# Mix stage: scale and shift moved from two GpSimd operations and a VectorE normalisation into two VectorE passes

**Trace summary.** How to read it: one execution, slowest core, us unless ns; L and a number is a source line. 1 busy time by engine, 2 the same in 40 slices (tenths; PEclk the granted TensorE clock), 3 DMA queues, 4 the chain that set the end, 5 groups by cost and what they waited for, 6 DMA issues and landing times. The chain is left out here.

```text
span 2060.9 us, 36949 instructions
## 1 busy us (share of the span) xinstructions
PE 1868.9 (91%) x13128; PEld 944.7 (46%) x13128; DVE 1709.2 (83%) x2969; ACT 1335.6 (65%) x2675; POOL 237.2 (12%) x187
## 2 busy tenths in 40 slices
PE   7844888898899999999999999999999996769998
PEld 4532333333444443444444344444434324538887
DVE  5965788898899999989999999989999604978886
ACT  3411555575677788877777887777788892226553
POOL 4720000000000000000000000000000002544442
PEclk9976789899999999999999999999999998989999
DMA  5862100000003000000200000010000004103331
GB/s 175 228 163 71 30 17 17 17 1 17 17 18 86 18 9 9 10 2 11 71 25 10 9 9 2 11 33 10 2 1 2 2 1 155 55 17 107 106 109 38
DMA packets 60924, 87.11 MB, mean 42 GB/s; under 512 B 10100, under 2 KB 34164, under 8 KB 60760
## 3 DMA queue, kind: packets, MB, share of 16 engines
q1 hardware_dynamic: 60760, 84.90, 14.2%
HBM read 58.19 MB, written 20.97 MB: 38 GB/s over the span
## 5 line engine op out<-in xcount | busy, mean ns | idle before, releaser
L941 DVE TENSOR_REDUCE mx<-banks 128x1 f32<-128x512 f32 (+3 forms) x2304 | 1311.6, 639 | 159.6 <-PE banks L847 130.3
L911 ACT ACTIVATE prob<-banks 128x512 f32<-128x512 f32 (+3 forms) x2304 | 1114.7, 595 | 354.8 <-PE banks L823 273.0
L847 PE MATMUL banks<-k_aug,q_aug 48*128 48x512 f32 (+3 forms) x2304 | 516.0, 443 | 67.7 <-POOL later_h L979 27.3
L882 PE MATMUL banks<-prob,v_all 128*17 128x512 f32 (+3 forms) x4608 | 577.0, 574 | 0.0
L823 PE MATMUL banks<-q_aug,k_aug 52*128 52x512 f32 (+3 forms) x2304 | 524.3, 452 | 44.2 <-DMA q_aug<-m_rows 40.3
L823 PEld LDWEIGHTS banks<-q_aug,k_aug 52*128 52x128 f32 x2304 | 229.2, 189 | 437.2 <-ACT prob L911 277.2
L847 PEld LDWEIGHTS banks<-k_aug,q_aug 48*128 48x128 f32 x2304 | 233.0, 190 | 320.3 <-ACT prob L911 202.4
L986 POOL CAST nm_p<-nm 128x16 fp32r<-128x16 f32 x32 | 6.8, 212 | 1468.2 <-DVE nm L947 1468.2
L882 PEld LDWEIGHTS banks<-prob,v_all 128*17 128x17 f32 x4608 | 77.5, 96 | 152.9 <-ACT prob L911 83.0
L855 PEld LDWEIGHTS banks<-id_h,later_h 64*128 64x128 f32 x1024 | 95.6, 195 | 2.8
L855 PE MATMUL banks<-id_h,later_h 64*128 64x128 f32 x1024 | 95.3, 260 | 0.0
(11 more groups left out here) (115 smaller groups left out, 1440.1 us busy)
## 6 DMA issues: line engine op xcount, KB each, us to landing
parts_scratch<-p SPq DMA_DIRECT2D x64, 256.0 KB, 4.2
w_s<-in_w SPq DMA_DIRECT2D x16, 1024.0 KB, 5.5
xs<-in_x SPq DMA_DIRECT2D x16, 512.0 KB, 4.6
k_aug<-parts_scratch SPq DMA_DIRECT2D x64, 128.0 KB, 2.7
q_aug<-parts_scratch SPq DMA_DIRECT2D x64, 128.0 KB, 2.5
cs<-in_rope SPq DMA_DIRECT2D x8, 512.0 KB, 5.8
k_aug<-parts_scratch SPq DMA_DIRECT2D x64, 64.0 KB, 2.6
q_aug<-parts_scratch SPq DMA_DIRECT2D x64, 64.0 KB, 2.6
```

The costliest lines, as they stand in the source:

```text
L847: mm = nc.tensor.matmul(bank(banks[r])[:, 0:width], q_aug[rows, n % QRING, b, t * P:(t + 1) * P], k_aug[rows, b, key_slot(n, kc)[0], 0:wid ...
L882: mm = nc.tensor.matmul(pv[32 * j:32 * j + VW, q0:CW], v_all[:, g, kb, j, :], prob[:, s % PROBS, j, q0:CW], start=(kb == 0), stop=(s == LA ...
L911: nc.scalar.activation(prob[:, s % PROBS, j, q0:CW], bank(from_bank)[:, q0:CW], ACT.Exp, scale=float(HD) ** -0.5).then_inc(act_read, 1)
L941: nc.vector.tensor_reduce(mx[:, n % QRING, r, b, t, kc:kc + 1], bank(from_bank)[:, 0:unit_width(i)], AX_X, ALU.max).then_inc(dve_read, 1)
```

**Old kernel.**

| | before |
|---|---|
| median of 3 runs | 2064.05 us (2062.23 to 2066.93) |
| the profiled execution, its own time | 2062.68 us |
| its span | 2060.9 us |
| mean granted clock of TensorE | 0.949 |
| busy PE, DVE, ACT, POOL | 1868.9 (91%), 1709.2 (83%), 1335.6 (65%), 237.2 (12%) us |
| mix: first load issued to start of the expert stage | 1709.8 to 1848.0 us of the span |

**Computes.**

```python
h = _layernorm(x, axis=-1) * (1 + ca) + sa
x = x + ga * _L0_attn_ref(h, ...)              # causal attention, 16 heads
h = _layernorm(x, axis=-1) * (1 + cb) + sb     # this line is what the change touches
x = x + gb * _L0_ffn_ref(h, ...)

# in _L0_ffn_ref, flat = h:
mu = jnp.mean(flat, axis=-1, keepdims=True)
var = jnp.mean((flat - mu) ** 2, axis=-1, keepdims=True)
xn = (flat - mu) * jax.lax.rsqrt(var + 1e-05) * ln_scale + ln_bias
x_attn = xn @ attn_w.T + attn_b + flat
xe = x_attn.reshape(2, 8, 256, 256)            # each expert gets fixed tokens
h = gelu(einsum('mend,edh->menh', xe, w1) + b1)
eo = einsum('menh,ehd->mend', h, w2) + b2
out = gelu(eo @ next_w.T + next_b)
```

**Change tried.** GpSimd's multiply and add (L1288, L1292) are gone. On VectorE the four `tensor_scalar` of `normalise(0)` are replaced by two rounds of four `scalar_tensor_tensor`: first `(x1 - mean) * row(1 + cb)`, then `(that) * rstd + row(sb)`, which writes `h2`. The first round needs only the moments, the second the inverse deviation. `h2_done` is now signalled by VectorE.

```diff
+            def scale_and_shift(i, off, src):
+                par = off % 2
+                for t in range(TILES):
+                    dve.wait_ge(mv_done[0], TILES * (i * 2 + off) + t + 1)
+                    nc.vector.scalar_tensor_tensor(out=xn[:, 0, par, t, :], in0=src(t), scalar=mv[:, 0, par, t, 0:1],
+                                                   in1=a["mod_bc"][:, 4 * D:5 * D], op0=ALU.subtract, op1=ALU.mult)\
+                        .then_inc(xn_done[0], 1)
+                dve.wait_ge(rstd_done[0], i * 2 + off + 1)
+                if off >= 2:
+                    dve.wait_ge(h2_ps, HALF * (i * 2 + off - 1))
+                for t in range(TILES):
+                    dve.wait_ge(xn_done[0], TILES * (i * 2 + off) + t + 1)
+                    mm = nc.vector.scalar_tensor_tensor(out=h2[:, par, t, :], in0=xn[:, 0, par, t, :],
+                                                        scalar=rstd[:, 0, par, t:t + 1], in1=a["mod_bc"][:, 3 * D:4 * D],
+                                                        op0=ALU.mult, op1=ALU.add)
+                mm.then_inc(h2_done, 1)
...
                 if there(i, off):
-                    if off >= 2:
-                        dve.wait_ge(scaled, i * 2 + off - 1)
-                    normalise(0, i, off, tile)
+                    scale_and_shift(i, off, tile)
...
                 pool.wait_ge(mv_done[k], TILES * (i * 2 + off + 1))
-                if off >= 2 or (k == 1 and off >= 1):
-                    pool.wait_ge(xn_done[k], (FREE if k else 0) + TILES * (i * 2 + off - 1))
+                if k == 0 and off >= 2:
+                    pool.wait_ge(h2_done, i * 2 + off - 1)
+                if k == 1 and off >= 1:
+                    pool.wait_ge(xn_done[1], FREE + TILES * (i * 2 + off - 1))
...
-                if there(i, off):
-
-                    pool.wait_ge(xn_done[0], TILES * (i * 2 + off + 1))
-                    if off >= 2:
-                        pool.wait_ge(h2_ps, HALF * (i * 2 + off - 1))
-                        pool.wait_ge(xn_done[1], FREE + TILES * (i * 2 + off - 1))
-                    nc.gpsimd.tensor_tensor(
-                        h2[:, par, :, :], xn[:, 0, par, :, :],
-                        a["mod_bc"][:, 4 * D:5 * D].unsqueeze(1).broadcast_to([P, TILES, D]), ALU.mult).then_inc(scaled, 1)
-                    pool.wait_ge(scaled, i * 2 + off + 1)
-                    nc.gpsimd.tensor_tensor(
-                        h2[:, par, :, :], h2[:, par, :, :],
-                        a["mod_bc"][:, 3 * D:4 * D].unsqueeze(1).broadcast_to([P, TILES, D]), ALU.add).then_inc(h2_done, 1)
```

More of the change, by code:

```diff
@@ L1044, in mix_block @@
         [sem(f"m_{name}{k}") for k in range(2)] for name in ("st_done", "mv_done", "var_done", "rstd_done", "xn_done"))
-    scaled, h2_done = sem("m_scaled"), sem("h2_done")
+    h2_done = sem("h2_done")
     h2_ps, x3_ps, h2T_ev, x3T_ev, at_ps, xa_done = (sem("h2_ps"), sem("x3_ps"), sem("h2T_ev"), sem("x3T_ev"),
```

**After the run.** The edit saved 0.98% of the run time.

The changed kernel took 2043.26 us (median of 5 runs, 2040.26 to 2052.29), the kernel before 2064.05 (median of 5, 2061.30 to 2069.93): a ratio of 0.9902, 95% interval 0.988 to 0.9924, or 20 us less, between 16 and 25. In a later comparison on another chip it was 0.9908 (0.9887 to 0.9929). The forecast was 2046, range 2040 to 2054.

What follows compares the result with a forecast made beforehand. VectorE's instruction chain was taken to bound mix at 13.3 us a slot. 3.4 + 6 x 2.6 - 1.0 = 18.0 us less gives 2046 us against the median of 2064.05; range 2040 to 2054.

Steps and rivals of the forecast that it cites:

- The bound and the mechanism: Mix, slots 1 to 7: VectorE's chain sets the slot and loses about 4 us to GpSimd's multiply and add.
- The new passes: VectorE in mix: eight scalar_tensor_tensor at a pace of 0.40 us, 3.2 us in all (2.7 to 3.8).
- The sum: Whole mix stage: slot 1, six later slots and the entry cost together make 18.0 us less.
- slot 0: First slot of mix: the first round fits VectorE's 1.57 us idle time for the power, so no gain.
- Slot 1: Second slot of mix: a wait for h2 goes and 7.07 us become 4.5, 3.4 us less.
- the entry to the steady state: PE's work from slot 2 delays the second half of slot 3's add, costing 1.0 us once.
- The tail: After slot 7 of mix nothing changes: from there on it stays 22.4 us.
- PE next: Middle slots: PE's 10.4 us come just under VectorE's 10.7, so a still faster VectorE brings only 0.3 us.
- Rival 1: GpSimd's small pair shuts the new passes out for 1.3 us a slot: about 10 us gained, 2054; chance 0.12.
- Rival 2: The scalar costs nothing more, so PE's 10.4 us set the slot: some 20 us gained, 2041 to 2044; chance 0.15.
- Rival 3: The stretch of xn<-h is not GpSimd's doing: 13 us slower, 2077; chance 0.02.
- Rival 4: PE at its lower clock becomes the bound, 17.7 us a slot: 23 us slower; chance 0.02 in full.

Runs made afterwards that it cites:

- e3: Kernel before with GpSimd's multiply left out (h2 lacks the scale row) and its add kept: 2048.64 us in one run.
- e4: Changed kernel plus two GpSimd multiplies of 128x1024 per slot into a tile nobody reads: 2083.20 us in one run.
- e1: Kernel before with GpSimd's multiply and add held until VectorE's four xn<-h of the same slot are done: 2049.70 us, ratio 0.9912.
- e6: Changed kernel with the immediate 0.0 in place of the mean per partition in the first round: 2043.70 us in one run.
- e9: Changed kernel run again, unedited, beside e10 on the same chip: 2045.42 us, ratio 0.9908 to the kernel before.
- e10: Changed kernel with GpSimd's low-part subtractions of the first expert's weights held until VectorE's last four xn<-h are done: 2037.13 us, ratio 0.986.
- e5: Changed kernel without its first round of four (neither mean nor scale row enters h2): 2040.92 us in one run.
- e8: Kernel before with both waits on GpSimd, that of e1 and that of e10, no operation moved: 2044.94 us, ratio 0.9904.

**Why the prediction was right, point by point.**

*The bound and the mechanism.* VectorE's chain set the slot, and 4 us of it were time shut out by GpSimd's long pair. e3, e4 and e1 each change the pair alone (halved, put back, moved in time), and the four instructions beside it follow: 3.35 us, 5.61 us in another place, 1.38 us. That is shown by runs.

*The new passes.* Forecast 0.46 to 0.49 us each and 3.2 us for eight; measured 0.473 and 0.480, and 3.14 us. e6 shows that the 0.06 us belong to the scalar per partition. `h2` is ready 3.3 us sooner in a slot, not 4 to 5, but nothing waited for it, as forecast.

*The sum.* Forecast 18.0 us less in mix; in the two profiled executions it is 122.0 - 102.5 = 19.4, and 20 by the ratio of the runs. By terms: slot 0 cost 0.4 us where nothing was forecast, and half of that is the shift round waiting for the power. Slot 1 gained 4.6 instead of 3.4. That is luck of the execution: PE's multiply beside it took 5.38 us, at a granted clock of 0.74 in slot 0, where it took 6.16 us before, at 0.50, so VectorE did not wait for it. In e9 and e10 it took 6.08 and 6.70 us, VectorE waited 0.42 and 1.04 us, and the gains were 4.1 and 3.4. Slots 2 to 7 gained 16.5 instead of 14.6, since a slot came to 10.46 us, not 10.7, and the entry to the steady state cost 0.6 us, not 1.0.

Of the 0.24 us in a slot, 0.06 are in the rewritten part, 4.44 us instead of 4.5. Some 0.12 lie ahead of it, in a wait that the prediction missed. Before, `xn<-x` could not start until the power of its own chunk was done, as in slot 4:

```profile
1776.32 1.04 POOL L1273 TENSOR_TENSOR rstd<-var_e,half_neg 128x4 f32<-128x4 f32 x1
1777.39 1.38 DVE L1219 TENSOR_SCALAR xn<-x,mv,rstd 128x256 f32 x4
```

It starts 0.03 us behind the end of the power. The first new round needs the moments alone, so from the start of the add to the first new pass it is 4.70 us (1774.36 - 1769.66), where it was 4.82 (1777.39 - 1772.57). The remaining 0.06 are in the base: the mean of before, 13.3, holds a stray gap of 0.29 us in slot 3, while the other slots from 4 on are 13.2 to 13.3 us.

*The tail.* Forecast unchanged, measured 1.2 us longer. The four stretched instructions take the same 9.4 us. What differs is PE behind them: the granted clock was 0.68 in the tail, 0.72 before, and the last product by `attn_w` took 6.71 us instead of 5.55. This varies between executions: in e9 it took 5.24 us, and slot 7 and the tail are together 32.5 us, 1.5 us less than in the first profile. So in the first profile the 1.2 us too many in the gain of slot 1 and the 1.2 us lost in the tail cancel by chance.

*PE next.* Right, and as close as stated: VectorE 10.46, PE 10.1 to 10.2 from multiply to multiply. e5 shows that another 1.56 us off VectorE is worth at most 0.6 in a middle slot.

*Rival 1, and the rule beside it.* The small pair costs nothing: the first round, with the power beside it, is 1.64 us, the second, without, 1.66. The Trainium skill, SBUF — State Buffer, section "SBUF: two separate sides", would let the power of 1.07 us shut out what overlaps it. For operations of 128x1024 its rule is what e4 shows; for this one of 128x4 the 1.64 us say otherwise, and the measurement decides. *Rival 2* names a time, 2041 to 2044, that holds the measured 2043.26, but not by its path: PE is next, as it says, but the scalar does cost, and a slot is VectorE's 10.46 us and not PE's. The medians cannot tell it from the sum; the slots do. *Rival 3* fell with e3 and e4. *Rival 4* did not come: the granted clock is 1.00 in slots 3 to 6.

**What to carry to other kernels.**

When the same VectorE instruction on the same shape has two durations in one profile, look at what GpSimd does in the longer one; its busy share (12% here) does not tell what it costs. The cure need not be to move the work: a wait that sets GpSimd's long operations beside VectorE's reads from PSUM gave as much here. After such a cure, look for the next place with the same pattern; here it was 8 us in the tail, for one line.

**What the runs showed of the hardware that I had not expected.**

The exclusion works by turns. Four VectorE instructions take 3.35 us beside one GpSimd operation of 2.35 us, 5.4 to 5.6 beside two and 9.4 beside four, about one instruction let through for each GpSimd operation, and about 2.0 us lost for each. VectorE alone pays: the GpSimd operations take 2.33 to 2.35 us each beside the stretched four of the kernel before, and 2.35 to 2.37 us in e1, beside VectorE's work on PSUM.

A `tensor_scalar` with one SBUF tensor input is shut out (5.44) like a `scalar_tensor_tensor` with two (5.61). Not shut out were `bn_stats` of an SBUF tile (1.41 us for four beside the pair in e8 at 1798.71, 1.37 to 1.41 without it) and the two additions with one input in PSUM and one in SBUF (0.69 and 1.40 us in e1).
